# Moving dt, the convolution taps, the output projection and the tail steps to other states of a Mamba scan loop

### Which function is being tuned?

```python
xz = layernorm(inputs) @ W_in                     # per core: 2048 x 1024
x, z = split(xz, 2)
x = silu(causal_conv4(x) + conv_b)                # depthwise, 4 taps, 2048 channels
dt_in, Bm, Cm = split(x @ W_x, [1024, 1040])
dt = softplus(dt_in @ W_dt + b_dt)
h_t = exp(dt_t * A) * h_(t-1) + dt_t * B_t * x_t  # 16 states per channel
y = (sum over states of h * C + x) * silu(z)
r = inputs + layernorm(y @ W_out)
out = r + layernorm(layernorm(r) @ W[idx] + b[idx])
```

### What does the change do?

dt (TensorE), softplus (ScalarE) and dt, dt*u (GpSimd) of tile n+1 move two states ahead, from 0, 3, 6 to 14 of the tile before, 1 and 4; for the first two tiles of a chunk they stay. The three taps of a GpSimd convolution, which stood in one piece, are placed one by one, two states apart (at 5, 6 and 8 states behind xz in the first chunk, where the whole stood at 6). The four halves of an output projection move from states 3, 4, 6, 7 to 3, 5, 7, 9 and its second copy from 10 to 11. The tail's statistics, norms, transposes and ffn move one or two states later, and the gate from state 4 to 5. No instruction is added or dropped.

```diff
@@ -241,6 +241,11 @@
             return v_tail if c == LASTC else po_tail
+        dt_time = {}
+        for n in range(1, NC * NT):
+            c_, j_ = n // NT, n % NT
+            dt_time[G(c_ - 1, 15, 2) if j_ == 0 else G(c_, 0, 0) if j_ == 1 else G(c_, j_ - 2, 14)] = n
+
         z_time = {5 * (j // 2) + 1 + j % 2: j for j in range(16)}
         crep_time = {s: 12 + i for i, s in enumerate((4, 5, 8, 10))}
@@ -474,20 +479,20 @@
             e.tensor_tensor(cb[:, b + 16:b + 32], x, cb[:, b:b + 16], ALU.subtract).then_inc(
                 po_cy.sem, po_cy.up("lo", n))
-        def pool_conv(e, c, j):
+        def pool_conv(e, c, j, k):
             n = c * NT + j
             raw, a = conv_slots(c, j)
             t = ctap[:, 0:CH]
-            e.wait_ge(ac_g.sem, ac_g.of("xz", c, "x", j))
-            for k in range(3):
-                if po_cv.n:
-                    e.wait_ge(po_cv.sem, po_cv.n)
-                e.tensor_scalar(t, raw[:, k:k + CH], wcol[:, j * 4 + k:j * 4 + k + 1], 1.0, ALU.mult,
-                                ALU.mult).then_inc(po_cv.sem, po_cv.up("tap", c, j, k))
+            if k == 0:
+                e.wait_ge(ac_g.sem, ac_g.of("xz", c, "x", j))
+            if po_cv.n:
                 e.wait_ge(po_cv.sem, po_cv.n)
-                e.tensor_tensor(a, a, t, ALU.add).then_inc(
-                    po_cv.sem, po_cv.up("conv", c, j) if k == 2 else po_cv.up("sum", c, j, k))
+            e.tensor_scalar(t, raw[:, k:k + CH], wcol[:, j * 4 + k:j * 4 + k + 1], 1.0, ALU.mult,
+                            ALU.mult).then_inc(po_cv.sem, po_cv.up("tap", c, j, k))
+            e.wait_ge(po_cv.sem, po_cv.n)
+            e.tensor_tensor(a, a, t, ALU.add).then_inc(
+                po_cv.sem, po_cv.up("conv", c, j) if k == 2 else po_cv.up("sum", c, j, k))
         def pool_norm(e, key, dst, src, o):
@@ -571,16 +576,16 @@
             g = G(c, it, s)
             if s == (8 if it < 15 else 10) and NT <= n + 1 < NC * NT:
                 pool_carry(e, n + 1)
-            if it < 15 and s == 6:
-                pool_dtw(e, n + 1)
+            if g - 6 in dt_time and it < 15:
+                pool_dtw(e, dt_time[g - 6])
             if it == 15 and s == 7 and c < LASTC:
                 pool_dtw(e, n + 1)
             if g - 2 in ln_time:
                 pool_lnorm(e, *ln_time[g - 2])
-            if c > 0 and it in (1, 4, 7, 10) and s == 14:
+            if c > 0 and it in (1, 4, 7, 10) and s == 15:
                 pool_norm1(e, c - 1, (it - 1) // 3)
                 pool_x2(e, c - 1, (it - 1) // 3)
-            if c > 0 and it in (2, 5, 8, 11) and s == 7:
+            if c > 0 and it in (2, 5, 8, 11) and s == 8:
                 pool_norm2(e, c - 1, (it - 2) // 3)
             if s == 4 and n + 2 < NC * NT:
                 pool_wdt(e, n + 2)
@@ -593,11 +598,10 @@
                 C, k = xz_time[g - 1]
                 if k + 2 < 32:
                     pool_win(e, C, k + 2)
-            t = g - 4 if c > 0 else g - 6
-            if t in xz_time:
-                C, k = xz_time[t]
-                if k % 2 == 0:
-                    pool_conv(e, C, k // 2)
+            for tap in range(3):
+                t = g - (4 + 2 * tap if c > 0 else (5, 6, 8)[tap])
+                if t in xz_time and xz_time[t][1] % 2 == 0:
+                    pool_conv(e, xz_time[t][0], xz_time[t][1] // 2, tap)
             if c < LASTC:
                 if it in (9, 10) and s == 0:
                     pool_wx(e, c + 1, it - 9)
@@ -613,7 +617,7 @@
                 if it == 15:
                     pool_diag(e, c + 1, s)
             if c > 0:
-                if it in (3, 6, 9, 12) and s == 10:
+                if it in (3, 6, 9, 12) and s == 11:
                     pool_norm3(e, c - 1, (it - 3) // 3)
                     pool_sum(e, c - 1, (it - 3) // 3)
@@ -851,12 +855,10 @@
                 pe_crep(e, c + 1, s - 6)
             if c > 0 and it == 0 and s < 6:
                 pe_crep(e, c, s + 10)
-            if c > 0 and it in (2, 5, 8, 11) and s in (10, 11):
-                pe_l2t(e, c - 1, (it - 2) // 3, s - 10)
-            if it < 15 and s == 0:
-                pe_dt(e, n + 1)
-            if it == 15 and s == 2 and c < LASTC:
-                pe_dt(e, n + 1)
+            if c > 0 and it in (2, 5, 8, 11) and s in (12, 13):
+                pe_l2t(e, c - 1, (it - 2) // 3, s - 12)
+            if g in dt_time:
+                pe_dt(e, dt_time[g])
             if g in z_time:
                 pe_xz(e, 0, 2 * z_time[g] + 1)
             if g in crep_time:
@@ -874,9 +876,9 @@
             if 0 <= o < 21:
                 lt, n2 = ((0, 0), (0, 1), (1, 0))[o // 7]
                 pe_out_last(e, lt, n2, o % 7 * 2, o % 7 * 2 + 2)
-            if c > 0 and it in (1, 4, 7, 10) and s in (3, 4, 6, 7):
-                pe_out(e, c - 1, (it - 1) // 3, (s - 3) // 3, (s - 3) % 3)
-            if c > 0 and it in (2, 5, 8, 11) and s == 14:
+            if c > 0 and it in (1, 4, 7, 10) and s in (3, 5, 7, 9):
+                pe_out(e, c - 1, (it - 1) // 3, (s - 3) // 4, (s - 3) % 4 // 2)
+            if c > 0 and it in (2, 5, 8, 11) and s == 15:
                 pe_ffn(e, c - 1, (it - 2) // 3, 0)
             if c > 0 and it in (3, 6, 9, 12) and s == 1:
                 pe_ffn(e, c - 1, (it - 3) // 3, 1)
@@ -1115,10 +1117,8 @@
             g = G(c, it, s)
             if s % 4 == 3 and c < LASTC:
                 ac_keep(e, G(c, it, s))
-            if it < 15 and s == 3:
-                ac_softplus(e, n + 1)
-            if it == 15 and s == 5 and c < LASTC:
-                ac_softplus(e, n + 1)
+            if g - 3 in dt_time:
+                ac_softplus(e, dt_time[g - 3])
             if s == (7 if it < 15 else 9) and NT <= n + 1 < NC * NT:
                 ac_d0exp(e, n + 1)
             if it < 15 and s == 10:
@@ -1132,8 +1132,8 @@
                 ac_crep(e, c + 1, s - 7)
             if c > 0 and it == 0 and s < 7:
                 ac_crep(e, c, s + 9)
-            if c > 0 and it in (2, 5, 8, 11) and s in (11, 12):
-                ac_l2t(e, c - 1, (it - 2) // 3, s - 11)
+            if c > 0 and it in (2, 5, 8, 11) and s in (13, 14):
+                ac_l2t(e, c - 1, (it - 2) // 3, s - 13)
             if g < 40 and g % 5 == 4:
                 ac_z(e, 0, g // 5 * 2)
                 ac_z(e, 0, g // 5 * 2 + 1)
@@ -1156,17 +1156,17 @@
                     ac_xp(e, c + 1, o // 5)
                 if (it, s) == (14, 9):
                     ac_bc(e, c + 1)
-            if c > 0 and it in (1, 4, 7, 10) and s in (7, 10):
-                ac_out(e, c - 1, (it - 1) // 3, (s - 7) // 3)
-            if c > 0 and it in (3, 6, 9, 12) and s in (0, 3):
-                ac_ffn(e, c - 1, (it - 3) // 3, s // 3)
+            if c > 0 and it in (1, 4, 7, 10) and s in (7, 11):
+                ac_out(e, c - 1, (it - 1) // 3, (s - 7) // 4)
+            if c > 0 and it in (3, 6, 9, 12) and s in (1, 4):
+                ac_ffn(e, c - 1, (it - 3) // 3, s // 4)
             if g - 1 in ln_time:
                 ac_rstd(e, v_ln, ln_time[g - 1], (ln_time[g - 1][1] % 2) * 16)
-            if c > 0 and it in (1, 4, 7, 10) and s == 13:
+            if c > 0 and it in (1, 4, 7, 10) and s == 14:
                 ac_rstd(e, v_tail, (c - 1, (it - 1) // 3, 1), 32)
-            if c > 0 and it in (2, 5, 8, 11) and s == 5:
+            if c > 0 and it in (2, 5, 8, 11) and s == 7:
                 ac_rstd(e, v_tail, (c - 1, (it - 2) // 3, 2), 32)
-            if c > 0 and it in (3, 6, 9, 12) and s == 8:
+            if c > 0 and it in (3, 6, 9, 12) and s == 9:
                 ac_rstd(e, v_tail, (c - 1, (it - 3) // 3, 3), 48)
         def scalar_program(e):
@@ -1354,15 +1354,15 @@
             g = G(c, it, s)
             if g >= GW and s % GW == 0:
                 v_prod(e, g // GW - 1)
-            if s == GW and n > 0:
+            if s == GW + 1 and n > 0:
                 v_gate(e, n - 1)
             if g in ln_time:
                 v_lstats(e, *ln_time[g])
-            if c > 0 and it in (1, 4, 7, 10) and s == 12:
+            if c > 0 and it in (1, 4, 7, 10) and s == 13:
                 v_tail1(e, c - 1, (it - 1) // 3)
-            if c > 0 and it in (2, 5, 8, 11) and s == 4:
+            if c > 0 and it in (2, 5, 8, 11) and s == 6:
                 v_tail2(e, c - 1, (it - 2) // 3)
-            if c > 0 and it in (3, 6, 9, 12) and s == 7:
+            if c > 0 and it in (3, 6, 9, 12) and s == 8:
                 v_tail3(e, c - 1, (it - 3) // 3)
         def vector_program(e):
```

### What does the profiler show before the change?

How to read it: one execution, slowest core, us unless ns; L and a number is a source line. 1 busy time by engine, 2 the same in 40 slices (tenths; PEclk the granted TensorE clock), 3 DMA queues, 4 the chain that set the end, 5 groups by cost and what they waited for, 6 DMA issues and landing times.

```text
span 1870.1 us, 38090 instructions; the slowest of 8 cores (1854.7 to 1870.1 us)
## 1 busy us (share of the span) xinstructions
PE 1404.7 (75%) x10593; PEld 792.8 (42%) x10593; DVE 1654.4 (88%) x1615; ACT 1354.3 (72%) x2449; POOL 1050.5 (56%) x1095
## 2 busy tenths in 40 slices
PE   6786677778787877788877778787887677666765
PEld 2343343334454444444544444444454444444432
DVE  6468999999999888989998989888999999999963
ACT  6488699997687787878677878778776665656622
POOL 2322588884567766876476877776362443344113
PEclk9889899998988988888989888898998787888788
DMA  9546455565433433333532343342412021111101
GB/s 165 91 74 122 74 91 94 104 110 109 83 63 60 78 68 68 74 74 66 116 63 41 72 85 70 62 95 45 86 35 58 15 60 32 29 36 33 52 1 45
DMA packets 93084, 131.00 MB, mean 70 GB/s; under 512 B 33108, under 2 KB 55892, under 8 KB 92884
## 3 DMA queue, kind: packets, MB, share of 16 engines
q0 software_dynamic: 34992, 73.84, 25.5%
q1 hardware_dynamic: 57892, 54.73, 10.0%
HBM read 179.30 MB, written 23.07 MB: 108 GB/s over the span
## 4 chain that ended last, share of the span: by engine, by line
PE 30%; DVE 23%; issue 18%; ACT 15%; POOL 10%; DMA 1%; DVEq 1%; ACTq 0%; POOLq 0%; SPq 0%
DVE hl L1276 14%; PE psY L792 6%; ACT da L1059 6%; PE psX L771 6%; PE psG L689 4%; PE psG L716 4%; PE psG L676 4%; DVE hm L1288 3%; DVE st L1229 3%; PE psG L754 2%; POOL lnb L486 2%; POOL cacc L489 2%; ACT L1059 2%; PE psG L728 1%; ACT L978 1%
## 5 line engine op out<-in xcount | busy, mean ns | idle before, releaser
L1276 DVE TENSOR_TENSOR_SCAN hl<-da,psX 128x512 bf16<-128x512 f32 x1024 | 1168.9, 1197 | 71.3 <-ACT da L1059 35.1
L1059 ACT ACTIVATE da<-dtt,pa 128x512 f32<-128x512 f32 x1024 | 721.5, 721 | 280.8 <-DVE hl L1276 276.6
L771 PE MATMUL psX<-diagB,wT 128*128 128x128 bf16 x4096 | 416.0, 234 | 345.4 <-DVE hl L1276 317.8
L771 PEld LDWEIGHTS psX<-diagB,wT 128*128 128x128 bf16 x4096 | 300.6, 104 | 511.5 <-issue 430.5
L1288 DVE TENSOR_TENSOR hm<-hl,crep 128x2048 bf16<-128x2048 bf16 x256 | 339.1, 1325 | 0.2 <-PE psY L792 0.2
L792 PE MATMUL psY<-hm,ident_sb 128*128 128x512 bf16 x1024 | 318.0, 441 | 1.5 <-DVE hm L1288 0.9
L676 PE MATMUL psG<-hT,win 128*128 128x512 bf16 x896 | 245.8, 424 | 8.1 <-ACT zst L978 4.2
L448 POOL TENSOR_TENSOR dtt<-dtt,sp 128x512 f32<-128x512 f32 x64 | 82.6, 1291 | 247.7 <-ACT sp L1043 243.0
L489 POOL TENSOR_TENSOR cacc<-cacc,lnb 128x512 f32<-128x512 f32 x144 | 203.4, 1413 | 21.7 <-POOL lnb L486 0.4
L486 POOL TENSOR_SCALAR lnb<-craw,wcol 128x512 f32<-128x512 f32 x144 | 134.1, 931 | 47.9 <-ACT tails L961 30.9
L778 PE MATMUL psX<-cb,ident_sb 128*128 128x1 bf16 x1536 | 153.9, 169 | 9.3 <-POOL cb L474 9.3
(11 more groups left out here) (144 smaller groups left out, 1794.7 us busy)
## 6 DMA issues: line engine op xcount, KB each, us to landing
win<-w_in POOLq DMA_DIRECT2D x112, 256.0 KB, 5.2
wdt<-w_dt POOLq DMA_DIRECT2D x64, 256.0 KB, 5.3
wxr<-w_x POOLq DMA_DIRECT2D x28, 512.0 KB, 6.6
xr<-x SPq DMA_DIRECT2D x20, 512.0 KB, 6.1
d_sz<-zst SPq DMA_DIRECT2D x64, 128.0 KB, 2.9
szl<-d_sz SPq DMA_DIRECT2D x64, 128.0 KB, 4.4
y<-fb SPq DMA_DIRECT2D x14, 512.0 KB, 3.5
d_yg<-ygs SPq DMA_DIRECT2D x48, 128.0 KB, 2.4
```

The source lines that it names most:

```text
L771: mm = e.matmul(psX[g % NX][:, q * 128:(q + 1) * 128], wT[:, p * CH + q * 128:p * CH + (q + 1) * 128], diagB[:, s * CH + q * 128:s * CH + ...
L1059: e.activation(da[:, b:b + CH], dtt[:, p * CH:(p + 1) * CH], AF.Exp, scale=pa[:, it * 16 + s:it * 16 + s + 1]).then_inc(ac_da.sem, ac_da.u ...
L1276: e.tensor_tensor_scan(hl[:, q * CH:(q + 1) * CH], da[:, b:b + CH], psX[g % NX][:, 0:CH], 0.0, ALU.mult, ALU.add).then_inc(v_ss.sem, v_ss. ...
```

### How fast was the old version?

| | |
|---|---|
| time, median of 3 (lowest to highest) | 1869.47 us (1866.43 to 1869.75) |
| profiled execution, span of the slowest core | 1870.1 us (cores 1854.7 to 1870.1) |
| VectorE (DVE) busy | 1654.4 us, 88% |
| TensorE (PE) busy | 1404.7 us, 75% |
| ScalarE (ACT) busy | 1354.3 us, 72% |
| GpSimd (POOL) busy | 1050.5 us, 56% |
| scans (L1276), 1024 of them | 1168.9 us, mean 1197 ns |
| products with C (L1288), 256 | 339.1 us, mean 1325 ns |

### What was predicted before the run?

VectorE, 88% busy, was taken to set the pace in the scan loop. Of 88.7 us of its waits 75 were to come back, less 20 that reappear: 1815 us, range 1788 to 1848.

### Did it help?

New time over old: 0.9844, so faster.

The change makes the kernel 1.6% faster: the ratio to the kernel before is 0.9844, with a 95% interval of 0.982 to 0.9869, some 29 us of 1869.6. That is clear of the noise, though less than 2%. Of its four runs two took 1841.8 and 1842.4 us; the other two, with one die at a lower clock, took 1884 and 1893 us and are left out of the ratio.

A forecast was written before the change was run, and what follows sets the result against it.

The forecast's parts named there:

- 75 us of waits recovered: VectorE in the scan loop: of 88.7 us of waits, nearly all 28.6 (statistics), 20 (decays) and some 26 (gate) come back.
- 20 that reappear: Waits expected to return, 20 us: TensorE gets y sums and dt in one state; ScalarE's burst moves rather than shrinks.
- the statistics' waits for the copied projection: VectorE's tail, four tiles in each of two chunks: nearly all of 28.6 us back, as fewer taps precede dt.
- the gate: VectorE's gate waiting for finished y: one scan later and dt matmuls out of TensorE's queue, some 26 of 30.4 us back.
- that scans would break even: VectorE's scans: 20 of 29.7 us of waits for ScalarE's decays come back, against 20 us of waits that reappear.
- the way to the other side: Tiles 2, 5, 8, 11: later residual addition, three taps before dt*u; eight 5.5 us stalls, with collision 1880 us; slower 0.05.
- the collision of y sums and dt at state 14: TensorE gets y sums and dt in state 14, with xz beside them in the first chunk; part of 20 us reappearing.

### Why the prediction had the right sign and about twice the gain

Forecast were 1815 us, within 1788 to 1848, by 75 us of waits recovered less 20 that reappear. The time fell by 29 us to about 1841: inside the range, which reached 33 us above the forecast, with about half of the forecast gain.

**The main cause of the outcome.** Shorter convolution pieces on GpSimd and the later gate take VectorE's waits away, and the later projection and first norm give 20 us back. With the convolution in one piece again the changed kernel took 1896.1 us, 54 us more and slower than before. With the gate's move alone the kernel before took 1855.2 instead of 1869.7 us. With the output projection and the first norm (statistics, rstd, norm and residual addition) put back to their old states, and all else changed, it took 1821.5 us.

**Right: the statistics' waits for the copied projection.** They were traced to the convolution ahead of dt on GpSimd, and 28.6 us were to vanish: 1.0 us is left. With projection and statistics at their old states and the convolution split it is 2.0 us, with both as changed and the convolution whole 8.0 us. (The forecast counted tile 13 among those where a convolution begins at state 3; the middle chunks have none there, which changes nothing in its sum.)

**Right, with both causes needed: the gate.** 26 of 30.4 us were expected, by one scan's delay and by dt leaving the queue ahead of the y sums. All of it went. The gate's move alone leaves 9.3 us; with the gate moved and dt put back to state 0 the middle chunks show 13.4 us again.

**Wrong: that scans would break even.** Of the 29.7 us that they waited for decays 20 were to come back, and 20 us of waits were to reappear. Instead decays cost 40.6 us, and input terms 24.8 where they had cost 8.7: 27 us more in all. This is the step that halved the gain, and three things lie in it.

First, the split could not give 20 us. The whole convolution's stalls lie in the middle chunks, and there scans waited 13.3 us for decays. The other 16.4 us fall ahead of 500 us, in the first chunk, and grew (first line before, second after, 150 to 500 us):

```profile
DVE hl L1276 <- ACT da L1059: 16.4, 10, 4.9
```

```profile
DVE hl L1276 <- ACT da L1061: 23.3, 10, 7.8
```

With dt, softplus and dt*u put back they are 14.0 us, and with the convolution in one piece again 23.5: the growth comes with dt's move, and the split takes nothing away here.

Second, the stalls moved. Those in tiles 1, 4, 7, 10 did go, but in tiles 2, 5, 8, 11 norm and residual addition start later, three taps follow, and only then dt. In tile 2 of the second chunk softplus was done at 585.67 us and dt began at 596.33; ScalarE stood 4.71 us, a scan 2.06 us. So the middle chunks' waits for decays are 17.3 us; with projection and first norm put back, 0.3. The forecast named this as the way to the other side and gave it too little weight in the sum: its size there (eight stalls of 5.5 us) is near the 4.7 to 5.0 us that ScalarE stood, eight times, but a scan lost only some 2 us of each.

Third, input terms with a carry wait 19.1 us in the middle chunks, where they had waited 5.6. This is not the same stall, as 17.6 us stay with projection and first norm put back; with dt put back to state 0 it is 6.3 us. The forecast had the collision of y sums and dt at state 14 among its 20 us, and it is real.

**The later norm also meets VectorE's products with C.** In all eight of these tiles the norm now begins while a product runs (in tile 2 of the second chunk at 580.38 us, the product from 579.82 to 581.02) and takes 4.29 us, and the four adds take 4.12 to 4.43. With the old states a product begins in the midst of the norm, which takes 3.77 us, and the adds mostly 3.34. As a tap's add is stretched there instead, only 0.9 us is lost by it from the norm's start to dt (15.95 us, and 15.08 with projection and first norm put back); the other 3.1 us by which dt comes later than in that run are the norm's later start.

**Not worth anything in this company: dt two states sooner.** With dt, softplus and dt*u put back, three of four runs took 1841.0 to 1844.0 us, the same as the change. What input terms and the first chunk's decays win by that is lost again: 13.4 us at the gate, 7 us at the statistics and 9.7 us at the middle chunks' decays.

**What another order on GpSimd did not repair.** With the three taps of those tiles put behind dt the kernel took 1859.9 us: the carry hardly waits, but ScalarE waits 27.3 us for the convolution's buffer and TensorE 28.6 us for the second norm. GpSimd is busy 58% of the span, yet from 580.4 to 604.3 us in tile 2 it has no gap of more than 0.3 us. The Trainium skill, "TensorE: Matmul & The Clock Gate", has a table of specifications at its head by which GpSimd's queue is a strict FIFO. The trace agrees: dt, 10.7 us after its last input, started the moment that the tap before it ended.

What stays open: how much of the 20 us is the projection's halves and how much the norm's start, since both were put back together; what the split convolution is worth on the kernel before by itself; and whether the 17.6 us of waits for input terms would go if dt were put back together with projection and first norm.

### What carries over to other kernels?

On an engine that runs its program in order, cut long helper work into pieces and let what other engines wait for pass between them; here, among the other moves, that is worth 54 us on an engine that is busy 58%. Before a step is moved later, read what follows it in the same engine's program up to the next thing that others wait for, in every phase of the interleave: the 3.1 us by which the norm started later ahead of a full stretch of GpSimd became 4.0 us at its end. A consumer that nothing waits for at once can move a step later cheaply: the gate's move alone gave 14.5 us. And split a wait's total by phase before counting on it: 16.4 of the 29.7 us lay where the move did not help.

### What did the runs show of the hardware?

GpSimd's operations are stretched when they begin while VectorE's bf16 product runs. In the changed kernel a tap's product that began together with one took 1.76 us, where 0.69 us is usual (tile 2, at 588.92); the lines are from GpSimd's and VectorE's order of time:

```profile
607.18 1.76 POOL L491 TENSOR_SCALAR lnb<-craw,wcol 128x512 f32<-128x512 f32 x1 [0.17 <-POOL cacc L494]
```

```profile
607.18 1.19 DVE L1288 TENSOR_TENSOR hm<-hl,crep 128x2048 bf16<-128x2048 bf16 x1
```

The 1.07 us added are nearly the product's 1.19. The Trainium skill, "GPSIMD Engine Reference", section "Key points", says that GpSimd shares its SBUF interfaces with VectorE and names VectorE's instructions in a two-port mode or with two SBUF inputs as what contends. The trace agrees on the contention, with the 1.76 us; which of the two it is no run here shows.

What counts is which of the two began first. Of the convolution's adds from 150 to 1750 us, the 22 that began inside a product, more than 0.15 us before its end, took 2.04 to 2.30 us, all others 1.26 to 1.28; among these are 23 in which a product began, and there it was the product that took 1.23 to 2.30 us, where 1.20 is usual. Not all of GpSimd's operations hold up the product so: in the kernel before this one began 1.8 us into the norm of 3.77 us at 575.93, and neither is longer.

```profile
577.69 1.20 DVE L1288 TENSOR_TENSOR hm<-hl,crep 128x2048 bf16<-128x2048 bf16 x1
```

TensorE's granted clock fell during a wait. Two stretches of the changed kernel (busy us and instructions of each engine, clock, DMA share, GB/s), and the xz matmuls in the slow one:

```profile
600.00:605.00 5.00, 3.60 (x28) 2.44 (x26) 5.00 (x5) 4.45 (x11) 4.81 (x6) 0.50 0.38 52
609.00:612.00 3.00, 3.00 (x22) 1.58 (x21) 1.72 (x2) 2.69 (x4) 2.72 (x4) 1.00 0.18 12
```

```profile
605.74 3.40 PE L680 MATMUL psG<-hT,win 128*128 128x512 bf16 x8
```

TensorE was idle for 2.97 us ahead of the transpose at 599.35; the clock was at its full level (1.00, 2.4 GHz) until 598, had fallen to half (1.2 GHz) by 599 and stood there until about 609. Eight xz matmuls took 3.40 us in that time; at 583.27, at the full level, they took 1.89. The 1.5 us lost come just ahead of the 1.64 us that a scan waited for its input term at 612.36. That the one makes the other was not tried: the kernel before has slow xz matmuls at the same place, 3.31 us.
